# Padding the plane words of a bit-plane dequantization into five rows, with each one-hot written as one run

## The chip, the cores and the metric

The program runs on the 8 cores of one Trainium2 chip. Each core works on 4 of the 32 images and no core waits for another. The metric is the device time of one execution in microseconds (us), which is that of the slowest core. Engines are named as the profile names them: PE is TensorE's matmul, PEld its weight load, DVE is VectorE, ACT is ScalarE, POOL is GpSimd, and SP issues the DMAs.

## What is computed

`x` is `[32, 64, 64, 2]`. Three parts follow each other, each with a residual (`h = tok(x)`, then `h + attn(layernorm(h))`, then `h + ffn(layernorm(h))`). The change touches the third alone, whose weights are stored as bit planes:

```python
# qweight: [8, 1024, 32] int32, plane p holds bit p of each weight's code; lut4: [1024, 16]
idx = bits(qweight[0]) | bits(qweight[1]) << 1 | bits(qweight[2]) << 2 | bits(qweight[3]) << 3
w_l = take_along_axis(lut4, idx, axis=1)          # [O, I]
w_h = the same with 8 planes and lut8
y   = where(norm(x) > 64, x @ w_h.T, x @ w_l.T) + bias
```

The input of this part comes out of a layernorm over 1,024 features, so its norm is at most 32, and the kernel computes `w_l` alone.

## The kernel before

Each core holds 256 tokens. The order of the work is written out by hand for each engine, with semaphores between them. In order of time: the token mixer and the first layernorm (to about 50 us of the profiled execution), products 0 to 7 for Q and K (to 104), products 8 to 11 for V with scores and softmax, the output projection for the first 128 tokens ("out0", from about 140) and the second ("out1", from about 162), and the feed-forward product (from about 177).

Beside all of this from 65 us on, the weights of the feed-forward part are dequantized in 64 **codebook steps**. Partition p of a tile stands for one of 16 output features and one of 8 codes. `match_first` (line 1176) and two calls of `match_plane` (line 1179) on VectorE turn the words of planes 0 to 2 into words of `words[:, 0]`, whose bit is 1 where the three plane bits are the partition's code. From them `one_hot(j)` (line 1118) makes the one-hots of feature block j, of 8 blocks: it shifts bit j of each byte to the place 0x40, which is 2.0 in fp8, and writes 2,048 words into one of two buffers, which lie over the words of planes 1 and 2 (these are no longer needed then). Codebook step d (line 526) is 8 matmuls of 64 columns on TensorE with such a one-hot as the weights and the codebook `coef` as the moving tensor. ScalarE copies the lower codebook half out of the bank (`codebook_copy`, line 838), and VectorE writes the upper half over it where plane 3 has a 1 (`codebook_select`, line 1133). For that it makes a byte mask for every 8 steps (line 1127): its source already lies in five rows of 52 words with one unused word between them, and its output is one run of 260.

Three rules order this around the change:

- `one_hot(j + 1)` stands on VectorE just ahead of the select of step 8j + 2. So `one_hot(1)` stands ahead of step 2, `one_hot(2)` of step 10, and so on to `one_hot(7)` ahead of step 50. `one_hot(0)` stands behind `match_plane(2)`.
- TensorE starts steps 8j to 8j + 7 only when `one_hot(j)` is done (`hot_ready`).
- A step's matmuls write a PSUM bank that an earlier step's select must have left (`dq_done`): the step four earlier for steps 0 to 34, two earlier for steps 35 to 44.

```python
def dq_bank(d):
    if d < WIDE:                          # WIDE = 35, the first step of out0
        return (D + SC)[d % 4]
    if d in steps_of("out1"):
        return (D + G)[d % 4]
    return D[d % 2]
```

Steps 0 to 2 lie in product 3, 3 to 9 in product 4, 10 to 17 in product 5, 18 to 25 in product 6, 26 to 34 in product 7, 35 to 44 in out0, 45 to 57 in out1 and 58 to 63 in the feed-forward product. Beside the steps VectorE has the rotation of Q and K (lines 1219 and 1220), `qk_low` (line 1224) and the residual sums (line 1302). GpSimd has the low parts of the weights (line 1418) and in products 4 to 7 a memset (line 1428) and two copies each (line 438).

Of the kernel before, what the change touches and what calls it, by code (L numbers as in the profile page):

```python
# [17 lines left out]
F32, F16, BF16, I32 = mybir.dt.float32, mybir.dt.float16, mybir.dt.bfloat16, mybir.dt.int32  # L18
U8, F8 = mybir.dt.uint8, mybir.dt.float8e4
ALU, ACT, AX = mybir.AluOpType, mybir.ActivationFunctionType, mybir.AxisListType  # L20

CORES = 8
P = 128
# [18 lines left out]
GROUPS, GO, CODES = 64, 16, 8  # L42
STEPS = 64

TOP_ROWS, TOP_ROW = 5, 52
TOP = TOP_ROWS * TOP_ROW
HOTS, MASKS = 4, 4

HOT_LEAD = 2

BYTES = 0x01010101
# [84 lines left out]
def part_of(d):  # L136

    e = E_ORDER[d // 4]
    return e // 2, e % 2 * 4 + d % 4
# [31 lines left out]
def build(nc, a, out):  # L171
    ctx = ExitStack()
    with ctx:
        def sb(name, shape, dt):
            return ctx.enter_context(nc.sbuf_tensor("s_" + name, shape, dt))

        def carver(region, words):
# [21 lines left out]
        const_i = sb("const_i", [P, 3], I32)  # L199
        ones = sb("ones", [P, P], F32)  # L200
        half_pi = sb("half_pi", [P, 1], F32)
        ident_b, mask_b = sb("ident_b", [P, P], BF16), sb("mask_b", [P, T], BF16)
        words = sb("words", [P, 3, GROUPS * 32], I32)
        coef = sb("coef", [P, GROUPS, 4 * GO], F16)
        lut = sb("lut", [P, GROUPS, 2], F32)
        lut_parts = sb("lut_parts", [P, GROUPS, 2, 2], F16)
        top_words = sb("top_words", [P, TOP_ROWS, TOP_ROW + 1], I32)
        top_mask = sb("top_mask", [P, MASKS, TOP], I32)

        ident, mask = const[:, C_IDENT], const[:, C_MASK]  # L210


        hot_words = words[:, 1:3].rearrange("p a (e w) -> p (a e) w", e=2)
        hot = words[:, 1:3].rearrange("p a b -> p (a b)").bitcast(F8).rearrange("p (e g c) -> p e g c", e=HOTS, c=P)
        top_bytes = top_mask[:, :, :].rearrange("p j w -> p (j w)").bitcast(U8).rearrange("p (j o) -> p j o", j=MASKS)


# [77 lines left out]
        S = {n: ctx.enter_context(nc.semaphore(n)) for n in (  # L295

            "ab_loaded const_loaded consti_loaded c_loaded words_loaded lut_loaded top_loaded "
            "w_loaded_0 w_loaded_1 w_loaded_2 w_loaded_3 "

            "w_hi w_lo_dve w_lo_pool masks_ready ready_consts "  # L300

            "dve_step pool_step u_ready u_abs exped a_turned turned turned_abs sined sined_pool grown grown_pool cg_ready "

# [87 lines left out]
        def tile_cols(t):  # L391
            return slice(t * P, (t + 1) * P)
# [11 lines left out]
        def dq_bank(d):  # L404

            if d < WIDE:
# [5 lines that stand above are left out]
        def bank_step_before(d):  # L412
            return max((e for e in range(d) if dq_bank(e) is dq_bank(d)), default=None)
# [9 lines left out]
        def wait_low(engine, m):  # L423

            if m in DVE_PIECES:
                engine.wait_ge(S["w_lo_dve"], DVE_PIECES.index(m) + 1)
            else:
                engine.wait_ge(S["w_lo_pool"], POOL_PIECES.index(m) + 1)
# [13 lines left out]
        @block.sync  # L442
        def _(sp):
            sp.dma_start(front, a["front"]).then_inc(S["ab_loaded"], 16)
            sp.dma_start(const[:, :], a["c_float"]).then_inc(S["const_loaded"], 16)
            sp.dma_start(c_in, a["c_t"]).then_inc(S["c_loaded"], 16)
            sp.dma_start(lut[:, :, :], a["lut_rows"]).then_inc(S["lut_loaded"], 16)

            def load_piece(m):
                if m >= STAGES:  # L450
                    wait_low(sp, m - STAGES)
                sp.dma_start(stage[:, m % STAGES], a["w_pieces"][m]).then_inc(S[f"w_loaded_{m % STAGES}"], 16)
            for m in range(STAGES):
                load_piece(m)
            sp.dma_start(const_i[:, :], a["c_int"]).then_inc(S["consti_loaded"], 16)
            sp.dma_start(words[:, :, :], a["plane_words"]).then_inc(S["words_loaded"], 16)
            sp.dma_start(top_words[:, :, :], a["top_words"]).then_inc(S["top_loaded"], 16)
            for m in range(STAGES, PIECES):
                load_piece(m)
            for n, (t, jos, _) in enumerate(OUT_PARTS):  # L460
                sp.wait_ge(S["out_ready"], n + 1)
                sp.dma_start(out[jos, :, tile_cols(t)].rearrange("j p c -> p j c"), resid[:, jos, tile_cols(t)]).then_inc(S["out_stored"], 16)
            sp.wait_ge(S["out_stored"], 16 * len(OUT_PARTS))

        @block.tensor
        def _(pe):
# [47 lines left out]
            def codebook_step(d):  # L514

                e, (j, blk) = d // 4, part_of(d)
                if d == 0:
                    pe.wait_ge(S["coef_ready"], GO)
                if d % 8 == 0:
                    pe.wait_ge(S["hot_ready"], d // 8 + 1)  # L520
                before = bank_step_before(d)
                if before is not None:
                    pe.wait_ge(S["dq_done"], before + 1)
                view = dq_bank(d)[:, :].rearrange("p (g n) -> p g n", g=8)
                for g in range(8):
                    last = nc.tensor.matmul(view[:, g], hot[:, e % HOTS, d % 4 * 8 + g], coef[:, blk * 8 + g], start=True, stop=True)  # L526
                last.then_inc(S["dq_pe"], 1)

            def product(n, between=lambda k: None):

                u, tile = n // 2, n % 2
                if 2 <= n < 10:
                    pe.wait_ge(S["rotated"], 2 * (n - 1))
                elif n >= 10:
                    pe.wait_ge(S["v_lo"], n - 9)
                if n == 8:
                    pe.wait_ge(S["x_ordered"], 8)
                steps = list(steps_of(n))
                for k in range(J):
                    between(k)  # L540
                    if n < 2 and k % (J // PARTS) == 0:
                        pe.wait_ge(S["x_lo"], PARTS * n + k // (J // PARTS) + 1)
                    if tile == 0 and k % 2 == 0:
                        wait_low(pe, 4 * u + k // 2)
                    for m, (xp, wp) in enumerate(PAIRS3):
                        x = x_t[:, xp, k] if n < 8 else x_images(xp, k)
                        last = nc.tensor.matmul(G[n % 2][:, :], x[:, tile * P:(tile + 1) * P], weights[:, u % SLOTS, wp, k],  # L547
                                                start=(k == 0 and m == 0), stop=(k == J - 1 and m == 2))
                    if k == J - 1:
                        last.then_inc(S["prod_pe"], 1)  # L550
                    first = FIRST_STEPS_FROM if n == 3 else 0
                    for d in spread(steps, J - first, k - first) if k >= first else ():
                        codebook_step(d)
# [442 lines left out]
        def _(dve):  # L996
            V = nc.vector
# [113 lines left out]
            def one_hot(j):  # L1111

                if j >= HOTS // 2:
                    dve.wait_ge(S["dq_pe"], 8 * (j - HOTS // 2) + 8)

                at = j % (HOTS // 2) * 2
                shift = (6 - j, ALU.logical_shift_left) if j <= 6 else (j - 6, ALU.logical_shift_right)
                V.tensor_scalar(hot_words[:, at:at + 2].rearrange("p e w -> p (e w)"), words[:, 0], shift[0], 0x40 * BYTES, shift[1],  # L1118
                                ALU.bitwise_and).then_inc(S["hot_ready"], 1)

            def codebook_select(d):
# [48 lines left out]
            hot_step = Step(dve, S["hot_step"])  # L1170

            def match_first():

                dve.wait_ge(S["consti_loaded"], 16)
                dve.wait_ge(S["words_loaded"], 16)
                hot_step.link(V.tensor_scalar(words[:, 0], words[:, 0], const_i[:, 0:1], None, ALU.bitwise_xor))

            def match_plane(pl, half=slice(0, GROUPS * 32)):
                hot_step.link(V.scalar_tensor_tensor(words[:, 0, half], words[:, pl, half], const_i[:, pl:pl + 1], words[:, 0, half],
                                                     ALU.bitwise_xor, ALU.bitwise_and))  # L1180

            table_sum(0)
# [10 lines left out]
            for m in PIECES_FRONT[:FRONT_BEFORE_LN1]:  # L1193
                piece_lo(m)
            match_first()
            mean(0)
            variance(0)
# [168 lines left out]
            for n, (t, jos, bank) in enumerate(OUT_PARTS):  # L1366
                dve.wait_ge(S["f_pe"], n + 1)
                dve.wait_ge(S["biased"], jos.stop)
                w = jos.stop - jos.start
# [181 lines left out]
```

## Time and profile before

| what | value |
|---|---|
| median of 3 runs | 206.16 us (206.0 to 206.84) |
| the profiled execution's own time | 207.03 us |
| span of its slowest core (core 0) | 205.2 us; the other cores 202.0 to 204.7 |
| busy on core 0 | PE 178.1, DVE 153.7, ACT 146.6, POOL 123.3 us |
| line 1118, `one_hot` | 8 instructions, 15.3 us, mean 1.918 |

The span runs from the first to the last instruction of a core; the execution's own time is 1.8 us longer, for what lies around it. Busy time is a sum over the whole span and says little by itself: whether a microsecond of VectorE costs one of the end is read from the place, by who waits for VectorE there and who is waited for next.

### The profile page before, as it was taken

To read this page: it belongs to the slowest core of one execution; us is meant where nothing else is said; L and a number is where in the kernel's file an instruction comes from. 1 tells how busy PE (TensorE), PEld (TensorE's weight loads), DVE (VectorE), ACT (ScalarE), POOL (GpSimd) and SP (SyncE) were. 2 spreads that over 40 slices of the span, in tenths; PEclk is the share of its full clock that TensorE was granted. 3 is DMA by queue.
4 is the path that set the end of the run, shared out by engine and by line. 5 is a ranking of instruction groups with operands and counts; after the bars stand their busy time and mean duration, and the time that the engine had idled before them with its cause. 6 is when DMAs were issued, how large, how long until landed. Compare 5 with 4: busy or idle time off the path is not lost.

```text
span 205.2 us, 6150 instructions; the slowest of 8 cores (202.0 to 205.2 us)
## 1 busy us (share of the span) xinstructions
PE 178.1 (87%) x2580; PEld 134.6 (66%) x2580; DVE 153.7 (75%) x287; ACT 146.6 (71%) x296; POOL 123.3 (60%) x101
## 2 busy tenths in 40 slices
PE   0048699998999989699997999997699999899995
PEld 0047699873444546365543554566599999899995
DVE  4999999996839695876977898998367678466301
ACT  7999789867969599799776979949955345426300
POOL 0049999499688699998860488652814093281000
PEclk9999789999888899999999999999789999999989
DMA  5999200236396453654533357310000000000311
GB/s 90 266 380 318 102 2 3 93 110 196 100 229 196 141 169 109 201 117 128 171 105 102 105 204 224 117 77 3 0 3 3 5 0 5 3 3 3 102 54 51
DMA packets 7835, 22.02 MB, mean 107 GB/s; under 512 B 896, under 2 KB 3456, under 8 KB 7680
## 3 DMA queue, kind: packets, MB, share of 16 engines
q1 hardware_dynamic: 7808, 21.64, 35.2%
q8 instruction: 20, 0.33, 0.7%
q14 instruction: 7, 0.06, 0.1%
HBM read 20.59 MB, written 1.05 MB: 105 GB/s over the span
## 4 chain that ended last, share of the span: by engine, by line
PE 48%; ACT 20%; DVE 19%; issue 7%; DMA 5%; DVEq 0%
PE bank L713 11%; PE bank L637 10%; PE bank L547 9%; ACT s_weights L751 5%; ACT s_stage L754 5%; PE bank L484 4%; PE bank L526 4%; DMA s_stage<-in_w_pieces 4%; PE bank L485 4%; DVE s_words L1118 3%; DVE s_wf_region L1133 2%; ACT s_coef L761 2%; ACT s_wf_region L838 2%; ACT s_work L878 2%; DVE s_work L1229 1%
## 5 line engine op out<-in xcount | busy, mean ns | idle before, releaser
L1418 POOL TENSOR_TENSOR s_weights<-s_stage,s_weights 128x1024 f16<-128x1024 f32 x25 | 58.1, 2332 | 17.8 <-ACT s_stage L754 17.7
L547 PE MATMUL bank<-s_weights,s_x_t 128*128 128x512 f16 x192 | 50.8, 400 | 0.7 <-DVE s_x_t L1167 0.7
L1133 DVE CAST_PREDICATED s_wf_region<-s_top_mask,bank 128x256 f16<-128x256 uint8 x64 | 24.8, 419 | 19.2 <-ACT s_wf_region L838 18.3
L838 ACT ACTIVATE s_wf_region<-bank 128x256 f16<-128x256 f32 x64 | 22.7, 395 | 20.4 <-PE bank L526 20.1
L751 ACT ACTIVATE s_weights<-s_stage 128x1024 f16<-128x1024 f32 x32 | 33.3, 1057 | 3.9 <-DMA s_stage<-in_w_pieces 3.9
L637 PE MATMUL bank<-s_work,s_weights 128*128 128x128 f16 x384 | 27.0, 223 | 3.0 <-DVE s_work L1263 3.0
L526 PEld LDWEIGHTS bank<-s_coef,s_words 128*128 128x128 fp8e4 x512 | 21.8, 98 | 11.8 <-DVE s_wf_region L1133 4.8
L547 PEld LDWEIGHTS bank<-s_weights,s_x_t 128*128 128x128 f16 x192 | 17.4, 102 | 17.5 <-issue 9.1
L526 PE MATMUL bank<-s_coef,s_words 128*128 128x64 f16 x512 | 25.0, 193 | 2.5 <-DVE s_wf_region L1133 2.5
L754 ACT ACTIVATE s_stage<-s_stage 128x1024 f32<-128x1024 f32 x25 | 26.4, 1056 | 0.0
L637 PEld LDWEIGHTS bank<-s_work,s_weights 128*128 128x128 f16 x384 | 22.8, 100 | 3.4 <-DVE s_work L1263 3.2
L713 PE MATMUL bank<-s_x_t,s_wf_region 128*128 128x128 f16 x384 | 23.3, 223 | 0.6 <-DVE s_resid L1302 0.6
L713 PEld LDWEIGHTS bank<-s_x_t,s_wf_region 128*128 128x128 f16 x384 | 22.4, 100 | 0.8 <-DVE s_resid L1302 0.8
L547 PE MATMUL bank<-s_weights,s_wf_region 128*128 128x512 f16 x96 | 22.8, 380 | 0.0
L484 PE MATMUL bank<-s_weights,s_wf_region 128*64 128x64 f32 x128 | 16.6, 234 | 2.2 <-DVE s_weights L1075 2.2
L470 PE MATMUL bank<-s_ones 128*128 128x128 f32 x40 | 6.9, 344 | 13.3 <-DVE s_work L1061 13.1
L1118 DVE TENSOR_SCALAR s_words<-s_words 128x2048 int32<-128x2048 int32 x8 | 15.3, 1918 | 0.0
L470 PEld LDWEIGHTS bank<-s_ones 128*128 128x128 f32 x40 | 6.4, 252 | 13.6 <-issue 13.0
L484 PEld LDWEIGHTS bank<-s_weights,s_wf_region 128*64 128x64 f32 x128 | 13.7, 149 | 2.5 <-DVE s_wf_region L1090 2.4
L547 PEld LDWEIGHTS bank<-s_weights,s_wf_region 128*128 128x128 f16 x96 | 8.7, 98 | 8.9
L1456 POOL TENSOR_TENSOR s_work<-s_work 128x512 f32<-128x512 f32 x8 | 8.2, 1041 | 8.5 <-DVE s_work L1253 8.5
L1370 DVE SCALAR_TENSOR_TENSOR s_resid<-bank,s_resid 128x256 f32<-128x256 f32 (+1 forms) x9 | 3.4, 394 | 10.8 <-PE bank L713 9.2
(140 smaller groups left out, 344.6 us busy)
## 6 DMA issues: line engine op xcount, KB each, us to landing
s_stage<-in_w_pieces SPq DMA_DIRECT2D x32, 512.0 KB, 4.3
s_words<-in_plane_words SPq DMA_DIRECT2D x1, 3072.0 KB, 17.2
out_h<-s_resid SPq DMA_DIRECT2D x7, 128.0 KB, 2.0
s_work<-in_c_t SPq DMA_DIRECT2D x1, 256.0 KB, 4.2
s_top_words<-in_top_words SPq DMA_DIRECT2D x1, 132.5 KB, 16.7
out_h<-s_resid SPq DMA_DIRECT2D x2, 64.0 KB, 1.5
s_const<-in_c_float SPq DMA_DIRECT2D x1, 111.0 KB, 2.2
s_work<-in_front SPq DMA_DIRECT2D x1, 82.0 KB, 2.0
```

The source lines that it names most:

```text
L470: nc.tensor.matmul(bank[:, 0:P], ones[:, :], ones[:, :], start=True, stop=True)
L484: nc.tensor.matmul(o, tab, w1[:, c, h].rearrange("p r i -> p (r i)"), start=True, stop=False)
L526: last = nc.tensor.matmul(view[:, g], hot[:, e % HOTS, d % 4 * 8 + g], coef[:, blk * 8 + g], start=True, stop=True)
L547: last = nc.tensor.matmul(G[n % 2][:, :], x[:, tile * P:(tile + 1) * P], weights[:, u % SLOTS, wp, k], start=(k == 0 and m == 0), stop=(k ...
L637: last = nc.tensor.matmul(OUTB[q % 2][:, half * P:(half + 1) * P], weights[:, u % SLOTS, wp, k, jo % 4 * P:(jo % 4 + 1) * P], o_t[:, xp, k ...
L713: last = nc.tensor.matmul(bank[:, at], wf[:, wp, k, jo * P:(jo + 1) * P], x_t[:, xp, k, tile_cols(t)], start=(k == 0 and m == 0 and jo == ...
L751: hi = A_(weights[:, u % SLOTS, 0, 2 * q:2 * q + 2].rearrange("p k o -> p (k o)"), stage[:, m % STAGES], ACT.Copy, scale=WS)
L754: hi = A_(stage[:, m % STAGES], stage[:, m % STAGES], ACT.Copy, scale=WS)
L838: A_(wf[:, :, j, blk * P:(blk + 1) * P], low, ACT.Copy).then_inc(S["dq_copied"], 1)
L1118: V.tensor_scalar(hot_words[:, at:at + 2].rearrange("p e w -> p (e w)"), words[:, 0], shift[0], 0x40 * BYTES, shift[1], ALU.bitwise_and).t ...
L1133: V.copy_predicated(wf[:, :, j, blk * P:(blk + 1) * P], top_bytes[:, j % MASKS, blk * P:(blk + 1) * P].unsqueeze(1).broadcast_to([P, 2, P] ...
L1418: Gp.tensor_tensor(w[:, 1], stage[:, m % STAGES], w[:, 0], ALU.subtract).then_inc(S["w_lo_pool"], 1)
```

## The change

The plane words get a new layout in memory. The 2,048 words of a plane and partition are followed by two words of zero, and these 2,050 words lie in five rows of 410, with one unused word behind each row. `match_first` and `match_plane` work on the five rows, in place as before. `one_hot` reads the five rows and writes one run of 2,050 words, without gaps, so that the matmuls find a block's bytes next to each other as before. The two buffers lie at words 0 and 2,050 of the region of planes 1 and 2. The load of the plane words has 6,165 words a partition in place of 6,144. Every engine has the same instructions in the same order as before, with the same waits; what differs is the access patterns of these lines and the start addresses of the one-hots.

```diff
+WORDS = 2048
+WORD_ROWS, WORD_ROW = 5, 410
+PADDED = WORD_ROWS * WORD_ROW
...
-        words = sb("words", [P, 3, GROUPS * 32], I32)
+        words = sb("words", [P, 3, WORD_ROWS, WORD_ROW + 1], I32)
...
-        hot_words = words[:, 1:3].rearrange("p a (e w) -> p (a e) w", e=2)
-        hot = words[:, 1:3].rearrange("p a b -> p (a b)").bitcast(F8).rearrange("p (e g c) -> p e g c", e=HOTS, c=P)
+        hot_region = words[:, 1:3].rearrange("p a r w -> p (a r w)")
+        hot_words = [hot_region[:, j * PADDED:(j + 1) * PADDED] for j in range(HOTS // 2)]
+        hot = [hot_words[e // 2][:, e % 2 * WORDS // 2:(e % 2 + 1) * WORDS // 2].bitcast(F8).rearrange("p (g c) -> p g c", c=P)
+               for e in range(HOTS)]
...
-                at = j % (HOTS // 2) * 2
                 shift = (6 - j, ALU.logical_shift_left) if j <= 6 else (j - 6, ALU.logical_shift_right)
-                V.tensor_scalar(hot_words[:, at:at + 2].rearrange("p e w -> p (e w)"), words[:, 0], shift[0], 0x40 * BYTES, shift[1],
+                V.tensor_scalar(hot_words[j % (HOTS // 2)], words[:, 0, :, 0:WORD_ROW], shift[0], 0x40 * BYTES, shift[1],
                                 ALU.bitwise_and).then_inc(S["hot_ready"], 1)
...
-                hot_step.link(V.tensor_scalar(words[:, 0], words[:, 0], const_i[:, 0:1], None, ALU.bitwise_xor))
-
-            def match_plane(pl, half=slice(0, GROUPS * 32)):
-                hot_step.link(V.scalar_tensor_tensor(words[:, 0, half], words[:, pl, half], const_i[:, pl:pl + 1], words[:, 0, half],
+                hot_step.link(V.tensor_scalar(words[:, 0, :, 0:WORD_ROW], words[:, 0, :, 0:WORD_ROW], const_i[:, 0:1], None, ALU.bitwise_xor))
+
+            def match_plane(pl):
+                first, plane = (words[:, k, :, 0:WORD_ROW] for k in (0, pl))
+                hot_step.link(V.scalar_tensor_tensor(first, plane, const_i[:, pl:pl + 1], first,
                                                      ALU.bitwise_xor, ALU.bitwise_and))
```

## Rows read from the trace of the kernel before

**Rows 1.** VectorE's timeline: start us, duration us, engine, line, operation, [idle before it <-releaser].
```profile
64.87 3.04 DVE L1118 TENSOR_SCALAR s_words<-s_words 128x2048 int32<-128x2048 int32 x1
...
72.07 2.65 DVE L1118 TENSOR_SCALAR s_words<-s_words 128x2048 int32<-128x2048 int32 x1
...
83.01 1.86 DVE L1118 TENSOR_SCALAR s_words<-s_words 128x2048 int32<-128x2048 int32 x1
...
88.28 0.43 DVE L1133 CAST_PREDICATED s_wf_region<-s_top_mask,bank 128x256 f16<-128x256 uint8 x1 [1.74 <-ACT s_wf_region L838]
...
91.18 1.53 DVE L1118 TENSOR_SCALAR s_words<-s_words 128x2048 int32<-128x2048 int32 x1
...
105.51 2.31 DVE L1118 TENSOR_SCALAR s_words<-s_words 128x2048 int32<-128x2048 int32 x1
...
158.83 1.22 DVE L1118 TENSOR_SCALAR s_words<-s_words 128x2048 int32<-128x2048 int32 x1
159.96 0.75 DVE L1133 CAST_PREDICATED s_wf_region<-s_top_mask,bank 128x256 f16<-128x256 uint8 x2
...
172.31 0.76 DVE L1133 CAST_PREDICATED s_wf_region<-s_top_mask,bank 128x256 f16<-128x256 uint8 x2 [0.42 <-ACT s_wf_region L838]
173.28 0.42 DVE L1133 CAST_PREDICATED s_wf_region<-s_top_mask,bank 128x256 f16<-128x256 uint8 x1 [0.21 <-ACT s_wf_region L838]
...
176.32 0.99 DVE L1133 CAST_PREDICATED s_wf_region<-s_top_mask,bank 128x256 f16<-128x256 uint8 x2
```

**Rows 2.** GpSimd's lines 1418 and 438: count, duration in ns (min/median/max), first and last start.
```profile
L1418 POOL TENSOR_TENSOR s_weights<-s_stage,s_weights x25: 2126/2133/3738, 43.3 to 147.2; 128x1024 f16<-128x1024 f32 x25
L438 POOL COPY s_wf_region<-s_x_t x8: 602/614/1618, 77.5 to 99.4; 128x512 f16<-128x512 f16 x8
```

**Rows 3.** VectorE by line and shape: xcount | busy us, mean ns | idle before.
```profile
L1179 DVE SCALAR_TENSOR_TENSOR s_words<-s_words,s_const_i 128x2048 int32<-128x2048 int32 x2 | 5.3, 2652 | 0.0
...
L1127 DVE TENSOR_SCALAR s_top_mask<-s_top_words 128x260 int32<-128x260 int32 x8 | 3.3, 415 | 0.0
...
L1014 DVE TENSOR_TENSOR s_work<-s_work 128x1024 f32<-128x1024 f32 x2 | 2.4, 1222 | 0.0
...
L1176 DVE TENSOR_SCALAR s_words<-s_words,s_const_i 128x2048 int32<-128x2048 int32 x1 | 1.3, 1276 | 0.0
```

**Rows 4.** TensorE's timeline, columns as in rows 1, at the places where it waited.
```profile
76.82 0.41 PE L526 MATMUL bank<-s_coef,s_words 128*128 128x64 f16 x8 [0.55 <-DVE s_wf_region L1133]
...
85.25 0.41 PE L526 MATMUL bank<-s_coef,s_words 128*128 128x64 f16 x8 [1.62 <-DVE s_wf_region L1133]
...
93.10 0.41 PE L526 MATMUL bank<-s_coef,s_words 128*128 128x64 f16 x8 [0.16 <-DVE s_wf_region L1133]
...
109.00 0.66 PE L560 MATMUL bank<-s_const,s_work 128*128 128x128 f32 x4 [1.72 <-DVE s_work L1220]
...
145.54 0.51 PE L637 MATMUL bank<-s_work,s_weights 128*128 128x128 f16 x6 [3.04 <-DVE s_work L1263]
...
160.44 0.41 PE L526 MATMUL bank<-s_coef,s_words 128*128 128x64 f16 x8
...
177.70 1.18 PE L713 MATMUL bank<-s_x_t,s_wf_region 128*128 128x128 f16 x18 [0.60 <-DVE s_resid L1302]
```

**Rows 5.** Stretches: length, busy PE, PEld, DVE, ACT, POOL (instructions), clock, DMA, GB/s.
```profile
71.00:79.00 8.00, 7.45 (x86) 4.34 (x85) 6.12 (x10) 8.00 (x15) 7.47 (x6) 1.00 0.55 162
...
109.00:121.00 12.00, 11.88 (x236) 6.09 (x237) 9.82 (x16) 10.80 (x13) 4.40 (x4) 1.00 0.36 126
...
146.00:150.00 4.00, 4.00 (x83) 3.80 (x81) 1.09 (x3) 3.09 (x6) 3.30 (x2) 0.57 0.00 0
```

**Rows 6.** ScalarE's timeline, columns as in rows 1.
```profile
85.69 0.38 ACT L838 ACTIVATE s_wf_region<-bank 128x256 f16<-128x256 f32 x1 [1.03 <-PE bank L526]
```

**Rows 7.** TensorE's timeline on core 4, at its first codebook step.
```profile
66.98 0.39 PE L526 MATMUL bank<-s_coef,s_words 128*128 128x64 f16 x8 [1.61 <-DVE s_words L1118]
```

**Rows 8.** Who waited for whom: us in total, times, longest us.
```profile
POOL s_weights L1418 <- ACT s_stage L754: 17.7, 13, 7.4
```

More of the change, by code:

```diff
@@ L455, in _ @@
             sp.dma_start(const_i[:, :], a["c_int"]).then_inc(S["consti_loaded"], 16)
-            sp.dma_start(words[:, :, :], a["plane_words"]).then_inc(S["words_loaded"], 16)
+            sp.dma_start(words[:, :, :, :], a["plane_words"]).then_inc(S["words_loaded"], 16)
             sp.dma_start(top_words[:, :, :], a["top_words"]).then_inc(S["top_loaded"], 16)
@@ L525, in codebook_step @@
                 for g in range(8):
-                    last = nc.tensor.matmul(view[:, g], hot[:, e % HOTS, d % 4 * 8 + g], coef[:, blk * 8 + g], start=True, stop=True)
+                    last = nc.tensor.matmul(view[:, g], hot[e % HOTS][:, d % 4 * 8 + g], coef[:, blk * 8 + g], start=True, stop=True)
                 last.then_inc(S["dq_pe"], 1)
@@ L1528 @@
     hot_planes = np.broadcast_to(hot_words, (GO, CODES, 3, GROUPS, 32))
+    plane_words = np.zeros((P, 3, WORD_ROWS, WORD_ROW + 1), np.int32)
+    plane_words[:, :, :, 0:WORD_ROW] = np.concatenate([hot_planes.reshape(P, 3, WORDS), np.zeros((P, 3, PADDED - WORDS), np.int32)],
+                                                      2).reshape(P, 3, WORD_ROWS, WORD_ROW)
     top = np.zeros((P, TOP_ROWS, TOP_ROW + 1), np.int32)
@@ L1538 @@
         "c_float": lay(c_float), "c_int": lay(c_int), "w_pieces": lay(pieces),
-        "plane_words": lay(hot_planes.reshape(P, 3, GROUPS * 32)), "top_words": lay(top), "lut_rows": lay(lut.reshape(P, GROUPS, 2)),
+        "plane_words": lay(plane_words), "top_words": lay(top), "lut_rows": lay(lut.reshape(P, GROUPS, 2)),
     }
```

## The prediction

> **What bounds the kernel now.** I read the spans of the cores first, then the page's sections, then the timelines of VectorE, GpSimd and TensorE around the eight one-hots. No engine bounds the whole: between 65 and 110 us TensorE, ScalarE and VectorE hand each other the codebook steps in a ring, and what one loses there the others mostly lose too.
>
> VectorE's timeline shows that the same one-hot of 2,048 words takes very different times [rows 1]. Passes 6 and 7 (one row stands for both) take 1.22 us with GpSimd idle. Passes 0 to 5 take 3.04, 2.65, 1.86, 1.53, 1.52 (not shown, as the fourth) and 2.31. GpSimd works beside these, and its operations stretch too: a weight piece that takes 2.13 us takes up to 3.74, and a copy of 0.61 up to 1.62 [rows 2]. The excess of the copy, 1.0 us, is about one undisturbed pass. So the two engines take turns there: a pass waits for the GpSimd operation that is running, and the next GpSimd operation waits for the pass.
>
> **What one pass will cost.** The trace has no 2,050-word pass from five rows into one run, but it has the same pattern in small: the top mask reads five rows of 52 words and writes one run of 260 in 0.415 us [rows 3]. A two-input operation, which gets one element through at a time, takes 1.222 us for 1,024 [rows 3]. The line through these two is (1.222 - 0.415)/(1,024 - 260) = 1.056 ns an element with 0.415 - 260 x 1.056 ns = 0.14 us fixed. Passes 6 and 7 fit it at two words at a time: 0.14 + 1,024 x 1.056 ns = 1.22. At that rate the top mask would take 0.28, so it goes at one word at a time, and 2,050 words come to 0.14 + 2,050 x 1.056 ns = 2.30 us. The lowest the pass could be is 1.22, if it kept its rate; the highest by a near row is the 2,048-word `match_plane`, 2.65 us on average, and that has a second input which also meets GpSimd [rows 3]. I take 2.30, since the top mask is the nearest in pattern. Its eight instances all lie at its mean, though GpSimd runs beside several, so I take the new pass as undisturbed at every place.
>
> Against before that is -0.74, -0.35, +0.44, +0.77, +0.78, -0.01, +1.08 and +1.08 us for passes 0 to 7, together +3.05 us of VectorE. What matters is which of them anybody waits for.
>
> **Passes 0 and 1: no gain on core 0.** The first of TensorE's waits in the ring is that at 76.82 [rows 4]; none is for pass 0, and its 0.74 go into slack. Pass 1 delays the selects behind it, and the 0.55 us at 76.82 are a wait for one of them. But ScalarE was busy for all 8.00 us from 71 to 79 [rows 5], and the select after the next comes from its queue; it goes no faster when TensorE goes on 0.35 earlier. I count 0.
>
> **Passes 2 to 4: the whole difference.** Pass 2 stands ahead of the select of step 10. TensorE's step 14 needs the bank of step 10, and waited 1.62 us for that select, at 85.25 [rows 4]. ScalarE then waited 1.03 for TensorE [rows 6], and VectorE 1.74 for ScalarE, at 88.28 [rows 1]. So the ring is closed here with no slack: 0.44 more on the pass is 0.44 more on everything behind it. Steps 22 and 30 meet the same after passes 3 and 4: TensorE waited 0.16 us at 93.10 [rows 4], and 0.15 in the other case. As both waits are already there, all of +0.77 and +0.78 is added. Behind pass 5 TensorE waits 1.72 us at 109.00 for the rotation that stands behind it on VectorE [rows 4], so its -0.01 counts. Sum so far 0.44 + 0.77 + 0.78 - 0.01 = 1.98.
>
> **Passes 6 and 7.** Pass 6, from 158.83, delays the select of step 42, which starts at 159.96 and ends 0.42 later [rows 1]. In out0 there are two banks, so step 44 needs that select: TensorE starts it at 160.44, 0.06 behind the select's end [rows 4]. In-order TensorE therefore loses all of 1.08. Pass 7 delays the selects of steps 50 and on, by four banks, and the residual sums. The place where it comes out is 177.70, where TensorE waited 0.60 us for the last residual sum [rows 4]. Until there VectorE has some slack. Two selects follow each other in 0.34 us when nothing holds them (a pair takes 0.76, one 0.42); step 53 starts 0.63 behind step 52, and the second of the pair at 176.32 starts 0.57 behind the first [rows 1]. That is 0.29 + 0.23 = 0.52 us of slack. The two idle spells of 0.42 ahead of a select are no slack: ScalarE's copy ahead of them stands behind a square that waits for VectorE's own residual sum. So pass 7 costs 1.08 - 0.52 = 0.56.
>
> **The preparation.** `match_plane` has two inputs before and after, and two words more: 2 x 1.056 ns, nothing. `match_first` is 1.28 us before [rows 3], 0.6 ns a word. Afterwards it has five rows on both sides. No row shows that form. From below it stays at 1.28; from above it takes a pass's 2.30, and 1.02 us more ahead of the first layernorm's mean. I take 1.28: it stays in place with the same pattern on both sides, as its own row of before, while the top mask differs between source and output. The Trainium skill ("VectorE: DVE Perf Modes", Mode 2x_2P) gives the condition for two elements a cycle from one source in SBUF as: outermost dimension even on both sides, or odd and equal on both. By it `one_hot` (five rows against one run) loses the mode and `match_first` (five against five) keeps it, so its sum would be the same as mine; if `match_first` fell by the top mask's row, the sum would be 1.02 larger at most. The load of the words is 21 of 6,144 words longer; VectorE did not idle ahead of `match_first` [rows 3], so the load has time. The different start addresses of the one-hots I take as free for TensorE.
>
> **The sum.** 1.98 + 1.08 + 0.56 = 3.62 us on core 0. Against the profiled execution's own 207.03 that is 210.65. The median of the runs is 0.87 lower, 206.16, so I predict **209.8 us**. A core like core 4 gains something back: there TensorE waited 1.61 us for pass 0 itself [rows 7], so 0.74 come off and it loses 2.9. If a run's slowest core is of that kind, the time is 209.0.
>
> **The rivals.**
> - *The rate does not change* (the engine goes on taking two words at a time): 206.2. Against it stands the top mask. 4 in 100.
> - *The last two passes are hidden.* If the 0.06 us at step 44 is no tie and there is more slack in out1 than I see, only 1.98 is left: 208.1. 14 in 100.
> - *Faster, by GpSimd's release.* GpSimd no longer waits for five passes, some 1 us each, and pass 0 and 1 end earlier. If the ring between 65 and 110 us is in truth paced by GpSimd's pieces (a load of the next weights starts when a piece is done), passes 2 to 4 cost nothing, and the 0.74 + 0.35 of passes 0 and 1 and up to 1 us of GpSimd per product come off; with the last two still lost (1.64), it is 206.2 - 1.1 - 3.0 + 1.6 = 203.7. It decides from the point where a GpSimd piece is waited for. Against it: GpSimd itself waited 17.7 us for ScalarE ahead of those pieces [rows 8]. The Trainium skill ("SBUF — State Buffer", Who interferes with whom) has GpSimd and a VectorE operation in a two-port mode exclude each other for a whole instruction; the stretched copies agree, up to 1.62 us in place of 0.61 [rows 2]. 7 in 100.
> - *`match_first` falls to the single rate too*: up to 1.02 more, 210.8. 11 in 100.
> - *The clock.* TensorE's longest wait in the ring grows from 1.62 to 2.06 us. Behind one of 1.72 the granted clock stayed at 1.00; behind one of 3.04, at 145.54, it was 0.57 from 146 to 150, near the lower level [rows 4, 5]. If it fell here, (1 - 0.57) x 4 = 1.7 us would be added: 211.5. 7 in 100.
>
> **How the numbers follow.** My forecast has the remaining 57 in 100. The range reaches from a little below the case with the last two passes hidden, 207.6, to a little above `match_first` at the single rate, 211.2; it leaves out the first and third rival, the clock, and a tail of the others, 2 in 10 together. A change under 0.5%, 1.0 us, can hardly be told from none in this kernel. Below 205.1 lies the GpSimd case (7 in 100); within 0.5% the unchanged rate and a tail of partly hidden costs (9); the rest, 84, is slower.
>
> **What would show it right or wrong.** Right: eight passes of line 1118 at 2.2 to 2.4 us without spread; GpSimd's copies all at 0.6; TensorE's wait at step 14 near 2.06, at steps 22 and 30 near 0.9, a new wait of about 1 us at step 44, and at 177.70 near 1.2; no wait for GpSimd anywhere. Wrong: passes that still spread, one-hots at the old 1.22 late in the kernel, a `match_first` of 2.3, waits that do not grow although the passes do, or a lower clock around step 14.

## The result: 209.92 us, and the profile after

The changed kernel took 209.92 us in the median of 4 runs (209.3 to 210.1), the kernel before 206.21 (206.0 to 206.84, 4 runs): a ratio of 1.0161, with a 95% interval of 1.0136 to 1.0186, which is 2.8 to 3.8 us. (The ratios here are taken over the single runs and can differ by some 0.2% from the quotient of two medians, here 1.018.) The forecast was 209.8 with a range of 207.6 to 211.2. Direction and time were right, but three of the steps under them were not: `match_first`, the gain of pass 0, and the clock. That the sum came so near is in part luck, as shown below.

All times here are of executions in which no whole group of cores ran at a lowered clock, and of one kernel, with filling and two pieces together, only two such executions are left from two tries.

The profiled execution took 210.1 us, with a span of 208.3 on its slowest core, core 2. Line numbers are about six higher than before: `one_hot` is now 1123, `match_first` 1181, `match_plane` 1185, the select 1138, a codebook step's matmuls 532.

VectorE's groups with different shapes kept apart, in the changed kernel (out<-in, count | busy us, mean ns | idle before):

```profile
L1123 DVE TENSOR_SCALAR s_words<-s_words 128x2050 int32<-128x2050 int32 x8 | 18.3, 2282 | 0.0
L1185 DVE SCALAR_TENSOR_TENSOR s_words<-s_words,s_const_i 128x2050 int32<-128x2050 int32 x2 | 5.3, 2653 | 0.0
L1181 DVE TENSOR_SCALAR s_words<-s_words,s_const_i 128x2050 int32<-128x2050 int32 x1 | 1.5, 1487 | 0.0
```

The eight passes now take 2.28 us each, with GpSimd at work or without; before they went from 1.22 to 3.04 [rows 1]. Together that is 18.3 us in place of 15.3: 8 x (2.282 - 1.918) = 2.91 us more, forecast 3.05. `match_plane` is unchanged [rows 3]: it has two inputs before and after. `match_first` rose from 1.28 to 1.49.

GpSimd's weight pieces on the page of the changed kernel, which shows core 2:

```profile
L1424 POOL TENSOR_TENSOR s_weights<-s_stage,s_weights 128x1024 f16<-128x1024 f32 x25 | 56.3, 2260 | 24.4 <-ACT s_stage L760 24.4
```

And its copies on core 2 (duration in ns: least, median, greatest):

```profile
L444 POOL COPY s_wf_region<-s_x_t x8: 601/609/614, 75.1 to 100.1; 128x512 f16<-128x512 f16 x8
```

No copy is stretched any more; the greatest was 1,618 ns before [rows 2], and is 625 over all cores now. The Trainium skill ("SBUF — State Buffer", Who interferes with whom) has a VectorE instruction with one input, outside the two-port modes, not contend with GpSimd; the trace agrees, as no pass and no copy spreads here. Pieces that run beside a `match_plane`, from 55 to 69 us, still stretch, to 3.81 us on core 2. GpSimd's wait for ScalarE ahead of the pieces grew: it was 17.7 us on core 0 [rows 8] and 13.0 to 17.7 over all cores of the kernel before, and is 19.3 to 24.4 now. What GpSimd gained it spends waiting.

TensorE's waits on core 0, whose granted clock was 1.000 throughout (start, length, what, [idle before <- releaser]):

```profile
66.45 0.39 PE L532 MATMUL bank<-s_coef,s_words 128*128 128x64 f16 x8 [0.88 <-DVE s_words L1123]
74.18 0.41 PE L532 MATMUL bank<-s_coef,s_words 128*128 128x64 f16 x8 [0.29 <-DVE s_wf_region L1138]
...
83.42 0.41 PE L532 MATMUL bank<-s_coef,s_words 128*128 128x64 f16 x8 [2.28 <-DVE s_wf_region L1138]
86.30 0.63 PE L566 MATMUL bank<-s_const,s_work 128*128 128x128 f32 x4
...
92.02 0.41 PE L532 MATMUL bank<-s_coef,s_words 128*128 128x64 f16 x8 [0.91 <-DVE s_wf_region L1138]
94.90 0.63 PE L566 MATMUL bank<-s_const,s_work 128*128 128x128 f32 x4
100.62 0.41 PE L532 MATMUL bank<-s_coef,s_words 128*128 128x64 f16 x8 [0.91 <-DVE s_wf_region L1138]
103.74 0.63 PE L566 MATMUL bank<-s_const,s_work 128*128 128x128 f32 x4
108.65 0.66 PE L566 MATMUL bank<-s_const,s_work 128*128 128x128 f32 x4 [1.69 <-DVE s_work L1226]
...
160.16 0.41 PE L532 MATMUL bank<-s_coef,s_words 128*128 128x64 f16 x8 [1.08 <-DVE s_wf_region L1138]
177.94 1.18 PE L719 MATMUL bank<-s_x_t,s_wf_region 128*128 128x128 f16 x18 [1.10 <-DVE s_resid L1308]
```

These are the waits of [rows 4] in the changed kernel, with those at the first codebook step and at step 44 added. Step 14 (83.42) waits 2.28 us in place of 1.62, steps 22 and 30 wait 0.91 each in place of 0.16, step 44 (160.16) 1.08 in place of none, the feed-forward product (177.94) 1.10 in place of 0.60. These five waits end at VectorE's selects or residual sums, which stand behind the passes on VectorE. The four rows of transposes (line 566) mark places in the order of the work: behind products 5, 6 and 7, and the last.

The same stretch on core 2:

```profile
84.17 0.61 PE L532 MATMUL bank<-s_coef,s_words 128*128 128x64 f16 x8 [2.28 <-DVE s_wf_region L1138]
84.59 1.47 PE L553 MATMUL bank<-s_weights,s_x_t 128*128 128x512 f16 x3
...
93.81 0.41 PE L532 MATMUL bank<-s_coef,s_words 128*128 128x64 f16 x8 [0.45 <-DVE s_wf_region L1138]
...
102.41 0.41 PE L532 MATMUL bank<-s_coef,s_words 128*128 128x64 f16 x8 [0.91 <-DVE s_wf_region L1138]
```

The wait is the same 2.28, but the eight matmuls behind it take 0.61 in place of 0.41 and the next three 1.47 (0.81 elsewhere). The windows from 82 to 92 us, all cores asked for, of cores 0 and 2 (columns as in rows 5):

```profile
core 0: us, PE busy (x) PEld busy (x) DVE busy (x) ACT busy (x) POOL busy (x), PEclk, DMA share, GB/s
82.00:92.00 10.00, 7.69 (x92) 4.58 (x92) 8.16 (x16) 7.67 (x16) 7.11 (x6) 1.00 0.39 130
...
core 2: us, PE busy (x) PEld busy (x) DVE busy (x) ACT busy (x) POOL busy (x), PEclk, DMA share, GB/s
82.00:92.00 10.00, 7.83 (x80) 4.74 (x81) 7.38 (x14) 6.83 (x14) 6.76 (x6) 0.83 0.44 151
```

The granted clock was 0.83 there on cores 2, 3 and 7 and 1.00 on the other five. The part of core 2 in which it was low comes right behind the wait:

```profile
84.20:88.00 3.80, 3.80 (x32) 2.14 (x33) 1.93 (x6) 2.67 (x5) 1.45 (x2) 0.59 0.41 143
88.00:92.00 4.00, 4.00 (x50) 2.57 (x48) 3.25 (x7) 3.01 (x7) 3.30 (x4) 1.00 0.38 132
```

That is 0.59 for 3.8 us, near the lower of the clock's two levels (1.2 and 2.4 GHz), and the full one from 88 us on. From step 14 to step 30 core 2 needs 102.41 - 84.17 = 18.24 us and core 0 100.62 - 83.42 = 17.20. The other two cores with the low clock need 18.37 and 18.39, the other four without it 17.20 or 17.21. So a core whose clock falls there loses 1.04 to 1.19 us; it would be more if the wait at step 22 did not give a part back (0.45 in place of 0.91).

### The profile page after: what moved, and what is told of

Read it like the earlier page. It is cut to its first block, busy times and chain, and to the rows that moved or that the text cites. A ratio compares the mean times of both kernels' runs of the same rounds, so it can differ in the third digit from the quotient of the medians.

```text
span 208.3 us, 6150 instructions; the slowest of 8 cores (204.8 to 208.3 us)
## 1 busy us (share of the span) xinstructions
PE 175.8 (84%) x2580; PEld 132.6 (64%) x2580; DVE 157.2 (75%) x287; ACT 146.6 (70%) x296; POOL 118.6 (57%) x101
## 4 chain that ended last, share of the span: by engine, by line
DVE 33%; PE 24%; ACT 21%; issue 13%; DMA 8%; DVEq 0%
PE bank L719 10%; DMA s_stage<-in_w_pieces 7%; ACT s_stage L760 5%; PE bank L643 5%; ACT s_weights L757 4%; DVE s_words L1123 4%; PE bank L532 3%; DVE s_wf_region L1138 3%; DVE s_wf_region L1096 3%; ACT s_wf_region L844 2%; DVE s_weights L1115 2%; DVE bank L1089 2%; ACT s_coef L767 2%; PE bank L553 2%; ACT s_work L884 2%
## 5 line engine op out<-in xcount | busy, mean ns | idle before, releaser
L1424 POOL TENSOR_TENSOR s_weights<-s_stage,s_weights 128x1024 f16<-128x1024 f32 x25 | 56.3, 2260 | 24.4 <-ACT s_stage L760 24.4
L553 PE MATMUL bank<-s_weights,s_x_t 128*128 128x512 f16 x192 | 48.8, 386 | 2.1 <-DVE s_x_t L1172 2.1
L1138 DVE CAST_PREDICATED s_wf_region<-s_top_mask,bank 128x256 f16<-128x256 uint8 x64 | 24.8, 420 | 19.3 <-ACT s_wf_region L844 18.4
L719 PE MATMUL bank<-s_x_t,s_wf_region 128*128 128x128 f16 x384 | 22.6, 219 | 1.1 <-DVE s_resid L1308 1.1
L719 PEld LDWEIGHTS bank<-s_x_t,s_wf_region 128*128 128x128 f16 x384 | 21.6, 98 | 1.3 <-DVE s_resid L1308 1.3
L476 PE MATMUL bank<-s_ones 128*128 128x128 f32 x40 | 7.5, 378 | 13.1 <-DVE s_work L1067 13.1
L1123 DVE TENSOR_SCALAR s_words<-s_words 128x2050 int32<-128x2050 int32 x8 | 18.3, 2282 | 0.0
L490 PE MATMUL bank<-s_weights,s_wf_region 128*64 128x64 f32 x128 | 15.1, 223 | 1.8 <-DVE s_weights L1081 1.8
L476 PEld LDWEIGHTS bank<-s_ones 128*128 128x128 f32 x40 | 7.4, 291 | 13.1 <-issue 13.1
L490 PEld LDWEIGHTS bank<-s_weights,s_wf_region 128*64 128x64 f32 x128 | 12.6, 138 | 2.1 <-DVE s_wf_region L1096 2.0
L1489 POOL TENSOR_TENSOR s_work<-s_resid,s_work 128x256 f32<-128x256 f32 x8 | 5.6, 726 | 10.3 <-DVE s_work L1316 6.3
## 6 DMA issues: line engine op xcount, KB each, us to landing
s_top_words<-in_top_words SPq DMA_DIRECT2D x1, 132.5 KB, 18.3
```

What stands on the lines that cost most here:

```text
L476: nc.tensor.matmul(bank[:, 0:P], ones[:, :], ones[:, :], start=True, stop=True)
L490: nc.tensor.matmul(o, tab, w1[:, c, h].rearrange("p r i -> p (r i)"), start=True, stop=False)
L719: last = nc.tensor.matmul(bank[:, at], wf[:, wp, k, jo * P:(jo + 1) * P], x_t[:, xp, k, tile_cols(t)], start=(k == 0 and m == 0 and jo == ...
L1123: V.tensor_scalar(hot_words[j % (HOTS // 2)], words[:, 0, :, 0:WORD_ROW], shift[0], 0x40 * BYTES, shift[1], ALU.bitwise_and).then_inc(S["h ...
L1138: V.copy_predicated(wf[:, :, j, blk * P:(blk + 1) * P], top_bytes[:, j % MASKS, blk * P:(blk + 1) * P].unsqueeze(1).broadcast_to([P, 2, P] ...
L1424: Gp.tensor_tensor(w[:, 1], stage[:, m % STAGES], w[:, 0], ALU.subtract).then_inc(S["w_lo_pool"], 1)
```

## The experiments

**The kernel before once more.** The forecast's sum was built on core 0 of one profiled execution, and there the clock was below 1.00 at 50 to 64 us. The kernel was profiled again, unchanged.

> The kernel before once more, for another profile of its eight cores: 206.2. Theory A: the fall of the clock to 0.81 to 0.87 between 50 and 64 us, which four cores of the first profile had and none of the changed kernel, comes and goes between executions, since both kernels are alike up to there. If it is there again on four cores, it belongs to the kernel before. Either way no core's clock falls between 82 and 92.

It took 206.01 us. The windows from 50 to 64 us of core 0, first in the execution that the prediction used, then in this one:

```profile
50.00:64.00 14.00, 13.71 (x57) 6.38 (x58) 9.95 (x14) 10.87 (x15) 10.90 (x6) 0.81 0.68 187
```

```profile
50.00:64.00 14.00, 13.97 (x69) 6.73 (x68) 11.69 (x14) 12.52 (x17) 12.75 (x6) 1.00 0.60 176
```

In the first, cores 0 to 3 had 0.81 to 0.87; in the second all eight had 1.00. So TensorE's lateness at the first codebook step on core 0, behind which pass 0 disappeared, belonged to that execution and not to the kernel. TensorE's timeline on core 6 of the second execution, which can be set beside core 0 after:

```profile
66.92 0.39 PE L526 MATMUL bank<-s_coef,s_words 128*128 128x64 f16 x8 [1.62 <-DVE s_words L1118]
...
75.02 0.41 PE L526 MATMUL bank<-s_coef,s_words 128*128 128x64 f16 x8 [0.66 <-DVE s_wf_region L1133]
...
83.45 0.41 PE L526 MATMUL bank<-s_coef,s_words 128*128 128x64 f16 x8 [1.62 <-DVE s_wf_region L1133]
86.34 0.63 PE L560 MATMUL bank<-s_const,s_work 128*128 128x128 f32 x4
...
94.18 0.63 PE L560 MATMUL bank<-s_const,s_work 128*128 128x128 f32 x4
102.25 0.64 PE L560 MATMUL bank<-s_const,s_work 128*128 128x128 f32 x4
107.20 0.66 PE L560 MATMUL bank<-s_const,s_work 128*128 128x128 f32 x4 [1.72 <-DVE s_work L1220]
...
174.97 1.18 PE L713 MATMUL bank<-s_x_t,s_wf_region 128*128 128x128 f16 x18 [0.59 <-DVE s_resid L1302]
```

| place on TensorE | before, core 6 | after, core 0 | later by | added since | forecast |
|---|---|---|---|---|---|
| step 0 (pass 0) | 66.92 | 66.45 | -0.47 | -0.47 | 0 |
| step 6 (pass 1) | 75.02 | 74.18 | -0.84 | -0.37 | 0 |
| step 14 (pass 2) | 83.45 | 83.42 | -0.03 | +0.81 | +0.44 |
| behind product 6 (pass 3) | 94.18 | 94.90 | +0.72 | +0.75 | +0.77 |
| behind product 7 (pass 4) | 102.25 | 103.74 | +1.49 | +0.77 | +0.78 |
| the last transposes (pass 5) | 107.20 | 108.65 | +1.45 | -0.04 | -0.01 |
| feed-forward product (passes 6, 7) | 174.97 | 177.94 | +2.97 | +1.52 | +1.64 |

Each "added since" is the change of "later by" from the row above. Pass 1's 0.37 is real, but is given back in full at step 14, where TensorE then waits that much longer: 0.81 = 0.44 + 0.37. Pass 0's gain stays. Core 6's own clock was 0.83 from 140 to 150 us; core 5 of the same execution, with 1.00 there, starts the feed-forward product at 174.91, so this hardly touches the comparison.

So a core at full clock loses 2.97 us. The fastest core of each execution says the same: its span was 201.7 us in the median of 31 executions of the kernel before (201.6 to 202.3), and 204.6, 204.8, 204.8 and 205.9 in the four of the changed one. The median of the slowest core lost 3.71, so some 0.7 us are left over, though the interval of 2.8 to 3.8 us does not by itself tell the two apart.

**Four rows in place of five.** The layout with an unused word behind each row stays; the number of rows is even.

```diff
-WORD_ROWS, WORD_ROW = 5, 410
+WORD_ROWS, WORD_ROW = 4, 512
```

> The changed kernel with four padded rows of 512 words in place of five of 410, so that source and output of a pass both have an even outermost dimension. Theory A (the loss is the pass's rate): the passes go back to 1.22 us undisturbed and 1.5 to 3.0 beside GpSimd, match_first to 1.28, and the time to that of before, 206.2 (205.7 to 206.7). Rival B (the loss is the padded layout: strided rows, shifted one-hot addresses, the longer load): the time stays at 209.9. Rival C (TensorE's clock, which falls behind the longer wait at step 14 on some cores): as A, since that wait is short again.

206.27 us in the median of ten executions against 206.21, ratio 0.9989 (0.9963 to 1.0015): no change. VectorE's timeline:

```profile
65.67 3.04 DVE L1123 TENSOR_SCALAR s_words<-s_words 128x2048 int32<-128x2048 int32 x1
72.20 2.65 DVE L1123 TENSOR_SCALAR s_words<-s_words 128x2048 int32<-128x2048 int32 x1
...
158.52 1.22 DVE L1123 TENSOR_SCALAR s_words<-s_words 128x2048 int32<-128x2048 int32 x1
```

The uneven passes of [rows 1] are back. The unused words between the rows and the longer load cost nothing. Besides the odd count of rows this takes away the two words of zero and the odd start address of the one-hots; TensorE's eight matmuls behind these take 0.41 us before and after, so the 3.7 us come from the odd count of rows.

**The last two passes in two pieces.** Four rows (1,640 words) and the fifth (410) as two instructions, for passes 6 and 7 alone.

```diff
+IN_TWO = (6, 7)
...
-V.tensor_scalar(hot_words[j % (HOTS // 2)], words[:, 0, :, 0:WORD_ROW], ...).then_inc(S["hot_ready"], 1)
+dst = hot_words[j % (HOTS // 2)]
+at = ((0, 4), (4, 5)) if j in IN_TWO else ((0, WORD_ROWS),)
+for r0, r1 in at:
+    last = V.tensor_scalar(dst[:, r0 * WORD_ROW:r1 * WORD_ROW], words[:, 0, r0:r1, 0:WORD_ROW], ...)
+last.then_inc(S["hot_ready"], 1)
```

> The changed kernel with passes 6 and 7 alone written as two instructions, four rows into 1,640 words and one row into 410. By the line of the rows of before they take 0.14 + 820 x 1.056 ns = 1.01 and 0.14 + 205 x 1.056 ns = 0.36 us at two words at a time, 1.36 together in place of 2.28. Theory A: TensorE's wait of 1.08 at step 44 falls to about 0.2 and the one at the feed-forward's start from 1.10 to about 0.6, and the time falls by 1.4 to 208.5 (208.0 to 209.0). Rival C: the slowest core is made by the clock at step 14, far ahead of these passes, but their waits add to it all the same; a fall under 0.5 us would say that the late passes are hidden on the slowest core.

208.28 us in the median of eight executions (207.84 to 210.12), ratio 1.0107 (1.0077 to 1.0137): 1.6 less than the changed kernel by the medians, 1.3 by the means, with intervals that just touch. The fastest core of an execution takes 203.1 or 203.2 us in six of the eight, some 1.6 less than in the changed kernel. VectorE's timeline (two instructions in a row, 1.29 us together):

```profile
160.28 1.29 DVE L1128 TENSOR_SCALAR s_words<-s_words 128x1640 int32<-128x1640 int32 x2
170.86 1.29 DVE L1128 TENSOR_SCALAR s_words<-s_words 128x1640 int32<-128x1640 int32 x2
```

TensorE's waits in the same profile: none at step 44 any more, and ahead of the feed-forward product

```profile
179.23 1.18 PE L721 MATMUL bank<-s_x_t,s_wf_region 128*128 128x128 f16 x18 [0.59 <-DVE s_resid L1314]
```

which is the wait of before. So passes 6 and 7 are worth some 1.5 us of the 3.7, and the two waits that are gone show it best: 1.08 and 0.51.

**TensorE kept at work during the long wait.** Eight matmuls of 512 columns into a bank that is free there, ahead of step 14's wait.

```diff
 before = bank_step_before(d)
+if d in FILL_AT:                         # FILL_AT = (14,)
+    pe.wait_ge(S["qk_lo"], 3)
+    for _ in range(FILLS):               # FILLS = 8
+        nc.tensor.matmul(TR[0][:, :], weights[:, 2, 0, 0, 0:P], x_t[:, 0, 0:2]..., start=True, stop=True)
```

> The changed kernel with 8 matmuls of 512 columns into a bank that is free then (0.216 us each, 1.73 together, results unused) ahead of TensorE's wait at step 14, which is 2.28 us long. They lengthen nothing as long as the wait is longer than they. Theory A alone: no change, 209.9 (209.4 to 210.4). Rival C: no core's granted clock falls between 82 and 92 us (on 3 of 8 cores it was 0.83 there), and the slowest core gains about 1 us: 208.9 (208.4 to 209.3).

209.15 us (208.6 to 209.88), ratio 1.0133 (1.0094 to 1.0172). TensorE's timeline:

```profile
84.68 0.41 PE L538 MATMUL bank<-s_coef,s_words 128*128 128x64 f16 x8 [0.55 <-DVE s_wf_region L1144]
```

The idle time left is 0.55 us, the eight matmuls behind it take 0.41 again, and the granted clock from 82 to 92 us was 1.00 on all eight cores. On the median it is 0.77 less than the changed kernel; the intervals overlap, so on times alone this size is not certain. What bears it out is which cores gain. The fastest core of each of the four executions takes 204.7 us, as in the changed kernel; the slowest takes 206.8 to 208.1 in place of 207.5 to 208.3. On core 1 of the profile with filling the feed-forward product starts at 177.92, on core 0 without it at 177.94: filling does nothing for a core whose clock stays up.

**Other places for the passes, first try.** Passes 2 to 6 of the kernel before stand one to four steps later.

```diff
-if d % 8 == HOT_LEAD and 8 <= d + 8 < STEPS + HOT_LEAD:
-    one_hot(d // 8 + 1)
+if d in HOT_AT:                           # HOT_AT = (2, 14, 22, 30, 35, 45, 50)
+    one_hot(HOT_AT.index(d) + 1)
```

> The kernel before with passes 2 to 6 at other places of VectorE's order: 2 to 4 four steps later, ahead of the selects of steps 14, 22 and 30, pass 5 ahead of step 35 and pass 6 ahead of step 45. If the place decides what a pass costs, the waits of 1.62 at step 14 and of 1.72 ahead of the eighth transposes get shorter by about 1 us each, and products 5 to 7 go towards ScalarE's 6.9 us of work each: 203.5 (202.5 to 205.0). If the ring has no slack at the later places either, 206.2 stays.

A miss: 211.46 us, ratio 1.0242 (1.0209 to 1.0276). TensorE's timeline:

```profile
86.37 0.41 PE L526 MATMUL bank<-s_coef,s_words 128*128 128x64 f16 x8 [2.70 <-DVE s_words L1118]
97.21 0.41 PE L526 MATMUL bank<-s_coef,s_words 128*128 128x64 f16 x8 [1.49 <-DVE s_words L1118]
107.27 0.41 PE L526 MATMUL bank<-s_coef,s_words 128*128 128x64 f16 x8 [2.37 <-DVE s_words L1118]
```

The expected 203.5 was wrong: the releaser is now the pass itself (line 1118) and not a select behind it. TensorE runs ahead of VectorE's selects by the banks, so a pass that stands two steps ahead of the block that needs it comes too late. That leaves earlier places.

**Earlier places, in both kernels.** The same edit with `HOT_AT = (2, 7, 15, 23, 32, 39, 48)`, two or three steps earlier than before for passes 2 to 7, in the changed kernel:

> The changed kernel (single-rate passes of 2.28 us) with passes 2 to 7 earlier in VectorE's order: ahead of the selects of steps 7, 15, 23, 32, 39 and 48, where VectorE sat idle for ScalarE (1.68 us ahead of step 7, 1.74 ahead of 15 and 23, 1.41 ahead of 32 in the kernel before). A buffer is free there, since TensorE has issued the last step that reads it. Theory A (a pass costs what it takes longer than the idle time it lies in): the waits at steps 14, 22 and 30 go to at most 0.3 us, TensorE's wait of 1.7 ahead of the eighth transposes shrinks by over 1 us, no clock falls at 82 to 92 us, and the time is 204.5 (203.0 to 206.0), below both kernels. Rival D (found with the passes moved later: TensorE or ScalarE is the next to be late at any other place): 209 or more.

and in the kernel before:

> The kernel before (double-rate passes) with the same places as e8_early_after. Theory A: as there, and the passes meet GpSimd again and so take 1.5 to 3.0 us: 204.0 (202.5 to 205.5). The difference to e8_early_after is what the rate is worth where passes lie in idle time: under 1 us either way in place of the 3.7 us between the two kernels. Rival D: 206 or more.

The changed kernel took 202.68 us, ratio 0.9836 (0.9804 to 0.9867), the kernel before 202.46, ratio 0.9817 (0.9788 to 0.9847), both against 206.25 on the same chip. Both came out below their expected ranges (203.0 to 206.0 and 202.5 to 205.5); the expected difference of under 1 us between them held. TensorE's waits from the first step to the last transposes in the changed kernel with early passes, on core 3, and one later wait:

```profile
66.45 0.39 PE L532 MATMUL bank<-s_coef,s_words 128*128 128x64 f16 x8 [0.87 <-DVE s_words L1123]
74.18 0.41 PE L532 MATMUL bank<-s_coef,s_words 128*128 128x64 f16 x8 [0.28 <-DVE s_wf_region L1138]
78.75 0.41 PE L532 MATMUL bank<-s_coef,s_words 128*128 128x64 f16 x8 [0.40 <-DVE s_wf_region L1138]
103.39 0.65 PE L566 MATMUL bank<-s_const,s_work 128*128 128x128 f32 x4 [0.37 <-DVE s_work L1226]
...
150.44 1.25 PE L617 MATMUL bank<-s_work 128*64 128x64 f16 x48 [0.34 <-DVE s_work L1263]
```

and up to the last transposes in the kernel before with early passes, on core 0:

```profile
66.92 0.39 PE L526 MATMUL bank<-s_coef,s_words 128*128 128x64 f16 x8 [1.61 <-DVE s_words L1118]
75.02 0.41 PE L526 MATMUL bank<-s_coef,s_words 128*128 128x64 f16 x8 [0.66 <-DVE s_wf_region L1133]
103.40 0.65 PE L560 MATMUL bank<-s_const,s_work 128*128 128x128 f32 x4 [0.34 <-DVE s_work L1220]
```

The waits at steps 14, 22 and 30 are gone from both, and with them the whole difference of the early part: the last transposes start at 103.39 and 103.40. The passes are as unlike as before (2.28 each against 1.23 to 3.04). Of the 3.7 us 0.2 are left between the medians, with overlapping intervals, and 0.75 between the two profiled executions. The latter lies in the late part: the wait of 0.34 at 150.44 is on all eight cores of the changed kernel and on none of the other, and core 3 starts the feed-forward product at 171.70 where core 0 of the other starts it at 170.82. So the price of a pass hangs on its place: the same slower rate costs 3.7 us where selects queue behind the passes that TensorE needs, and under one where they don't. Both are the fastest kernels of this study, and nothing here shows the one without the change to be slower than the other.

**Forty-one rows of 50.** An odd count again, but a nearly even split; one execution.

```diff
-WORD_ROWS, WORD_ROW = 5, 410
+WORD_ROWS, WORD_ROW = 41, 50
```

> The changed kernel with 41 rows of 50 words in place of five of 410, the same 2,050 words. match_first took 1.49 us in place of the 1.28 that was forecast. Theory A: VectorE takes two rows at a time there, one from each half, so that five rows cost as much as three at single rate, 0.14 + 1,230 x 1.056 ns = 1.44; with 41 rows it is 21, 0.14 + 1,050 x 1.056 ns = 1.25. Rival: rows themselves cost something, and 41 take longer than five, over 1.6. The passes stay at 2.28 (41 rows against one run), unless rows cost something.

VectorE's groups:

```profile
L1123 DVE TENSOR_SCALAR s_words<-s_words 128x2050 int32<-128x2050 int32 x8 | 18.3, 2282 | 0.0
L1181 DVE TENSOR_SCALAR s_words<-s_words,s_const_i 128x2050 int32<-128x2050 int32 x1 | 1.3, 1301 | 0.0
```

The passes do not change; `match_first` falls from 1,487 to 1,301 ns, and TensorE's first codebook step comes 0.21 us earlier than in the changed kernel (66.24 on core 3, in place of 66.45). In the run with four rows of 512 it was 1,274. Both times lie 0.05 above the expected 1.44 and 1.25, and their difference is the expected one. If the rows are worked through in two halves side by side, the longer half sets the time: three rows of five (1,230 words), 21 of 41 (1,050), two of four (1,024). Over the even case that is 206 and 26 words, at 1.056 ns 0.217 and 0.027 us more; measured are 0.213 and 0.027. The Trainium skill ("Vector Engine (DVE) Microarchitecture Reference", Performance modes — why throughput varies by op and dtype) has the first port take the larger half of an odd outermost count; the two runs agree. The one execution took 210.94 us, too few to compare with 209.92; its clock from 82 to 92 us fell on five of the eight cores, among them the slowest, behind the same wait of 2.28.

**Filling and two pieces together.** Both edits above in one kernel.

> The same kernel as e10_fill_and_two, whose runs were disturbed, with the same expectation: 207.6 (207.1 to 208.1) if the loss is a sum of three parts, near 208.4 if they overlap.

The two executions took 207.51 and 207.48 us. They fit the sum of the two gains (209.92 - 1.64 - 0.77 = 207.51), but two times without an interval are no measurement of it.

## Why the prediction came out as it did

- **The cost of a pass: right.** Forecast 2.30 us for all eight, measured 2.27 to 2.29 on every core. The top mask with its five rows into one run was the right row to go by, and the run with four rows shows that the row count alone does it.
- **`match_first`: wrong.** Forecast 1.28, since it has five rows on both sides; measured 1.49. The choice between "stays" and "falls to a pass's time" missed the third possibility, that it keeps two rows at a time but with five rows needs the time of three. Its 0.21 us lie ahead of everything: they are most of why pass 0 gains TensorE 0.47 and not 0.74, as the run with 41 rows shows, which got them back.
- **Passes 0 and 1, no gain: pass 0 wrong, pass 1 right in the end.** The rows of core 0 were those of an execution with a lowered clock just ahead; TensorE came late there and did not wait for pass 0. On cores at full clock it waits 1.5 to 1.6 us for it (core 4 of [rows 7] was such a core), and the gain stays. Pass 1's gain is given back at step 14, with the wait there 2.28 in place of the forecast 2.06: TensorE does come earlier to step 14, but the select that it waits for comes no earlier, as the prediction said (ScalarE was busy for all 11.00 us from 71 to 82 again).
- **Passes 2 to 4: right** in size (+0.44 net of what pass 1 gives back, +0.75, +0.77) and in place (waits of 0.91 at steps 22 and 30, forecast about 0.9).
- **Pass 5: right**, -0.04 for -0.01.
- **Passes 6 and 7: right.** A new wait of 1.08 at step 44, 1.10 ahead of the feed-forward product (forecast 1.2); 1.52 in sum on the trace and 1.3 to 1.6 when undone, forecast 1.64. The rival in which they are hidden is out.
- **GpSimd's release: out, as forecast.** GpSimd is freed of the passes (copies of 0.6 us, 118.6 us busy on core 2, where the second execution of the kernel before has 123.4) and waits some 6 us longer for ScalarE. TensorE's one wait for it, 0.15 us at 59.78 on core 0, lies ahead of the codebook steps and was there before (0.17 on core 3 of the second execution).
- **The clock: wrong.** It stood among the rivals with 7 in 100 and came true on three of eight cores, and then at 1.04 to 1.19 us and not 1.7, as the wait at step 22 gives back 0.46. As the slowest core sets the time, a few cores are enough. The wait behind which it fell was 2.28 us and not the 2.06 that the rival was priced by.

So the sum of 3.62 us hit 3.71 with errors of some size against each other, and that is luck: the early part is 0.53 smaller than summed and the late part 0.12, and about 0.7 that was not in the sum comes on top on the slowest core. The clock at step 14 fits that size, since filling the wait gave 0.77 back and only on cores other than the fastest; but the share is not measured clear of the noise, and it is not the whole story of every slow core. Core 4, the second slowest of the profiled execution (207.6), had 1.00 at step 14 and 0.75 from 140 to 150 us, behind a wait of 3.04 that the kernel before has too. The prediction's second figure, 2.9 us for a core that does wait for pass 0, was the better description of a core (measured 2.97).

What is open: why the clock falls on some cores and not on others behind an equal wait. The runs show how often, not why.

## What to carry to other kernels

An operation's longer time costs what the waiting engine behind it waits, not what the operation adds: before an element rate is traded against contention with GpSimd, ask where each of its instructions stands, and first try moving it into the idle time of its engine, which here was worth 3.8 us in the kernel before and left under 1 us of the rate's price. When rows or pads are added to an operand, count rows on both sides: here four rows into one run took 1.22 us undisturbed, five into one run 2.28, and five into five 1.49 in place of 1.28, the cost of the longer half. And build a sum on cores whose granted clock was full, or look at two executions first: one lowered clock just ahead hid a wait that the other traces show.

## What the runs showed of the hardware

- **The clock behind a wait of some 2.3 us.** Behind step 14's wait of 2.28 us TensorE's granted clock in the 10 us from 82 to 92 was 0.83 on 3, 3 and 5 of 8 cores (the changed kernel, the one with late passes in two, the one with 41 rows). With the passes later, where the wait was 2.70 us on the slowest core, it was 0.83 on 4 of 8. Behind waits of 1.62 (the kernel before, twice, and four rows) and of 0.55 (filled) it was 1.00 on all. TensorE had been at work ahead of it either way: in the changed kernel 10.51 of 10.80 us from 71 us on core 2, where the clock then fell, and 9.81 of 10.10 on core 0, where it did not. Each count of cores is of one execution.
- **Filling helps.** Eight matmuls whose result nobody reads, 1.7 us of a wait of 2.28, and the clock stayed at 1.00 on all eight cores, in one execution with filling alone and in one with the two pieces added.
- **Even against odd rows** into one run change a VectorE instruction with one input from 1.22 to 2.28 us for nearly the same words (2,048 and 2,050), and take it out of GpSimd's way at the same time: 2.28 us with no spread against 1.22 to 3.04.
